# A two-norm displaced convolution with a Hadamard product: whole-batch stages recast as four quarters in a pipeline

**Trace summary.** One profiled execution on the slowest core, in us unless ns is written; L12 is line 12 of the kernel. 1 busy time (PEld: TensorE's weight loads), 2 busy tenths in 40 slices (PEclk: granted clock), 3 DMA queues, 4 the chain that ended last, 5 costly groups with the idle time before them and its releaser, 6 DMA issues.

```text
span 361.2 us, 3084 instructions
## 1 busy us (share of the span) xinstructions
PE 162.4 (45%) x804; PEld 98.4 (27%) x804; DVE 246.9 (68%) x322; ACT 159.2 (44%) x205; POOL 124.9 (35%) x62
## 2 busy tenths in 40 slices
PE   0000004682796890300000008677676776767782
PEld 0000003682796790300000003222222222222230
DVE  1999999771874764100000047999999999899995
ACT  1029994940311200100000078787777777687720
POOL 0000000000521112000000007797979797979750
PEclk9999999995698996555555558698989889898898
DMA  6999999994388974373373300724996566874449
GB/s 227 414 410 409 409 370 355 406 249 102 71 216 216 279 210 122 53 87 44 44 87 44 44 0 17 292 100 186 356 373 248 191 147 198 311 294 181 190 181 360
DMA packets 21545, 76.67 MB, mean 212 GB/s; under 512 B 3824, under 2 KB 3952, under 8 KB 21376
## 3 DMA queue, kind: packets, MB, share of 16 engines
q1 hardware_dynamic: 18992, 69.62, 57.0%
q0 software_dynamic: 1616, 4.78, 4.8%
q10 hardware_dynamic: 912, 2.02, 4.7%
HBM read 46.42 MB, written 29.99 MB: 212 GB/s over the span
## 4 chain that ended last, share of the span: by engine, by line
DMA 25%; DVE 18%; issue 18%; another core or an unknown queue 16%; SPq 9%; ACTq 5%; ACT 5%; PE 2%; DVEq 0%; POOLq 0%
DMA ring<-x_pad 19%; DVE ring L917 9%; DVE parts L260 6%; SPq L267 5%; ACTq L267 5%; ACT blk L513 3%; DMA ring<-x_rows 2%; DMA blk<-x_pad 2%; DMA stat_rows<-blk_stat 2%; ACT parts L546 1%; SPq L271 1%; PE ps L656 1%; DVE blk_half L845 1%; PE ps L573 1%
## 5 line engine op out<-in xcount | busy, mean ns | idle before, releaser
L656 PE MATMUL ps<-parts,had_sb 128*128 128x512 f16 x384 | 101.6, 426 | 101.9 <-DVE parts L260 98.3
L513 ACT ACTIVATE blk<-ring,gn 128x1024 f32<-128x1024 f32 x48 | 58.6, 1230 | 85.4 <-DMA ring<-x_rows 59.9
L656 PEld LDWEIGHTS ps<-parts,had_sb 128*128 128x128 f16 x384 | 39.5, 107 | 163.7 <-DVE parts L260 105.2
L260 DVE TENSOR_TENSOR parts<-blk,parts 128x1024 f16<-128x1024 f32 x33 | 64.1, 1948 | 2.5 <-ACT parts L546 2.5
L917 DVE SCALAR_TENSOR_TENSOR ring<-ps,ring 128x1024 f32<-128x1024 f32 x48 | 57.2, 1210 | 0.0
L249 POOL TENSOR_TENSOR other_a<-blk 128x1024 f32<-128x1024 f32 x8 | 24.2, 3025 | 90.8 <-ACT parts L546 73.4
L253 POOL TENSOR_TENSOR blk<-blk 128x1024 f32<-128x1024 f32 x15 | 48.4, 3224 | 1.2
L582 PE MATMUL ps<-geo_sb,blk 128*128 128x128 f32 x72 | 13.6, 357 | 69.6 <-DMA blk<-x_pad 56.3
L595 PE MATMUL ps<-parts 128*128 128x64 f32 (+4 forms) x306 | 41.3, 301 | 7.3 <-ACT parts L475 6.2
L546 ACT ACTIVATE parts<-blk 128x1024 f16<-128x1024 f32 x40 | 41.2, 1048 | 4.2 <-POOL blk L253 2.8
L595 PEld LDWEIGHTS ps<-parts 128*128 128x128 f32 x306 | 40.7, 216 | 8.1 <-ACT parts L475 6.6
(11 more groups left out here) (105 smaller groups left out, 116.0 us busy)
## 6 DMA issues: line engine op xcount, KB each, us to landing
ring<-x_pad SPq DMA_DIRECT2D x20, 1536.0 KB, 15.3
out<-ring SPq DMA_DIRECT2D x13, 1536.0 KB, 6.3
blk<-x_pad SPq DMA_DIRECT2D x18, 512.0 KB, 8.3
x_rows<-blk POOLq DMA_DIRECT2D x9, 512.0 KB, 4.3
out<-ring SPq DMA_DIRECT2D x9, 512.0 KB, 3.7
ring<-x_rows ACTq DMA_DIRECT2D x5, 384.0 KB
ring<-x_rows SPq DMA_DIRECT2D x4, 384.0 KB
ring<-x_rows SPq DMA_DIRECT2D x9, 128.0 KB
```

The source lines that it names most:

```text
L260: eng.tensor_tensor(parts[:, n % 2, 1, s, :], source, parts[:, n % 2, 0, s, :], ALU.subtract).then_inc(low_done[s], 1)
L513: act.activation(target, ring[:, t, place_of(i), :], ACT.Identity, bias=gn[:, t, i % BATCH, 1:2], scale=gn[:, t, i % BATCH, 0:1]).then_inc ...
L656: last = pe.matmul(sums[:, h, :], had_sb[:, sign, :], parts[:, n % 2, part, s, 512 * h:512 * (h + 1)], start=(at == 0 and part == 0), stop ...
```

**Old kernel.**

| | before |
|---|---|
| time, median of three | 356.97 us |
| profiled execution, span | 361.2 us |
| PE busy | 162.4 us (45%) |
| PE weight load busy | 98.4 us (27%) |
| DVE busy | 246.9 us (68%) |
| ACT busy | 159.2 us (44%) |
| POOL busy | 124.9 us (35%) |
| DMA | 76.67 MB, mean 212 GB/s |

**Reference program.**

```
x: 16 x 384 x 32 x 32 fp32, offset: 48 x 2
x = x + displace(gn(x), offset)      # gn: 32 groups of 12 channels, per batch
x = x + hadamard(gn(x))

displace: channel block f (8 channels) is shifted by round(64 * offset[f]) pixels,
          zero outside, then filtered with a 3 x 3 Gaussian for the part behind the point
hadamard: y = pad(x, 512 channels) @ H512 / sqrt(512), the first 384 channels kept
```

**Modification.** The 16 batches become four quarters of four. Each quarter has its own statistics, group sums, displaced units, store, gather and second norm, and these steps of quarter w+1 are placed between the products of quarter w on each engine. A unit now holds up to four displaced blocks (32 partitions each, 8 channels x 4 batches); its convolution multiplies 32 columns of weights for each block, into 32 partitions of PSUM each. The patched rows return by indirect DMA. In the last stage the second norm's scale is folded into the weights, so tiles a and c are multiplied in fp32 from the ring itself; only tile b is rounded to fp16 and given a remainder. The three outputs of a batch accumulate in one PSUM pair: H(a-b+c) is read out, 2Hb is added for the second, -2Hc for the third. The norm's bias goes through a small product of its own. The ring has 10 places. Cut to its core:

```diff
-RING = 12
+QUARTERS, QUARTER = 4, 4
+RING = 10
+FAST, UNITS, PER_UNIT = 9, 3, 4
+ROWS_OF = (128, 128, 32)
+SLOTS_OF = (4, 4, 1)
+ORDER = (1, 0, 2)
+def dve_tiles(i):
+    return (0, 1) if i < QUARTER else (0,) if i % QUARTER in (0, 3) else ()
...
+            for n in range(BATCH):
+                w, j = n // QUARTER, n % QUARTER
+                store(n, 1)
+                store(n, 0)
+                if j == 2 and w + 1 < QUARTERS:
+                    more_blocks(w + 1)
+                if n >= 1 and n - 1 + RING < BATCH:
+                    load(n - 1 + RING)
+                store(n, 2)
+                if j == 2 and w + 2 < QUARTERS:
+                    fetch(w + 2)
...
+            def gather_rows(q, slots):
+                for k in range(2):
+                    first_place = place_of(QUARTER * q + 2 * k)
+                    for t in range(CT):
+                        pool.indirect_dma_start(
+                            ring[:, t, first_place:first_place + 2, :].rearrange("p b n -> p (b n)"), None,
+                            x1_rows[q][0:BIND * slots, :].rearrange("r (k n) -> (r k) n", k=2), bass.IndirectOffsetOnAxis(index[:, t, k:k + 1], 0),
+                            bounds_check=2 * BIND * slots - 1, oob_is_err=False).then_inc(gathered[t][k], 16)
...
+            def weights(n):
+                q, b = n // QUARTER, n % QUARTER
+                pool.wait_ge(scale_ready, q + 1)
+                if n >= 4:
+                    pool.wait_ge(product_done, CT * (n - 3))
+                pool.tensor_scalar(w_c[:, n % 4, 0, :], geo_of("h"), scale[:, q % 2, 2, b:b + 1], None, ALU.mult)
+                pool.tensor_scalar(w_c[:, n % 4, 1, :], geo_of("h"), scale[:, q % 2, 2, b:b + 1], -2.0, ALU.mult, ALU.mult)
+                pool.tensor_scalar(w_a[:, n % 4, :], geo_of("h"), scale[:, q % 2, 0, b:b + 1], None, ALU.mult).then_inc(weights_ready, 1)
...
+            def high(n, s):
+                q, b = n // QUARTER, n % QUARTER
+                act.wait_ge(scale_ready, q + 1)
+                act.wait_ge(gathered[1 + s][b // 2], 16 * (q + 1))
+                if n >= 2:
+                    act.wait_ge(product_done, CT * (n - 2) + 2 + s)
+                act.activation(parts[:, n % 2, 0, s, :], ring[:, 1 + s, place_of(n), :], ACT.Copy,
+                               scale=scale[:, q % 2, 1 + s, b:b + 1]).then_inc(high_done[s], 1)
...
+            def convolve_strips(slots):
+                for bank in range(2):
+                    for j in range(3 * bank, 3 * bank + 5):
+                        lo = max(4 * j - 1, 16 * bank)
+                        hi = min(4 * j + 5, 16 * bank + 16)
+                        for s, k in enumerate(slots):
+                            last = pe.matmul(summed[32 * s:32 * s + 32, bank, 32 * (lo - 16 * bank):32 * (hi - 16 * bank)],
+                                             flip[:, j, 32 * s:32 * s + 32], conv_w[:, k, lo - (4 * j - 1):hi - (4 * j - 1), :],
+                                             start=(j == 3 * bank), stop=(j == 3 * bank + 4), skip_group_check=True)
+                return last
...
-            operands = (((2, 0), (0, 0)), ((2, 1), (0, 0)), ((2, 0), (1, 0)))
-            for n in range(BATCH):
-                for m in range(CT):
-                    if CT * n + m >= 4:
-                        pe.wait_ge(result_done, CT * n + m - 3)
-                    sums = ps[(CT * n + m) % 4]
-                    for at, (s, sign) in enumerate(operands[m]):
-                        pe.wait_ge(low_done[s], n + 1)
-                        for h in range(2):
-                            for part in range(2):
-                                last = pe.matmul(sums[:, h, :], had_sb[:, sign, :],
-                                                 parts[:, n % 2, part, s, 512 * h:512 * (h + 1)],
-                                                 start=(at == 0 and part == 0), stop=(at == 1 and part == 1))
-                    last.then_inc(product_done, 1)
+            def product_a(n):
+                q, b = n // QUARTER, n % QUARTER
+                pe.wait_ge(weights_ready, n + 1)
+                pe.wait_ge(gathered[0][b // 2], 16 * (q + 1))
+                if n >= 2:
+                    pe.wait_ge(result_done, CT * (n - 1))
+                for h in range(2):
+                    pe.matmul(ps[n % 2][:, h, :], w_a[:, n % 4, :], ring[:, 0, place_of(n), 512 * h:512 * (h + 1)],
+                              start=True, stop=False, skip_group_check=True)
+            def product(n, s, sign, stop):
+                for part in range(2):
+                    if part == 0:
+                        pe.wait_ge(high_done[s], n + 1)
+                    else:
+                        pe.wait_ge(vector_low, n + 1)
+                    for h in range(2):
+                        last = pe.matmul(ps[n % 2][:, h, :], had_sb[:, 128 * sign:128 * (sign + 1)], parts[:, n % 2, part, s, 512 * h:512 * (h + 1)],
+                                         start=False, stop=stop and part == 1, skip_group_check=True)
+                return last
+            def product_c(n, twice):
+                pe.wait_ge(gathered[2][n % QUARTER // 2], 16 * (n // QUARTER + 1))
+                for h in range(2):
+                    last = pe.matmul(ps[n % 2][:, h, :], w_c[:, n % 4, twice, :], ring[:, 2, place_of(n), 512 * h:512 * (h + 1)],
+                                     start=False, stop=True, skip_group_check=True)
+                return last
+            def products_bc(n):
+                product_c(n, 0)
+                product(n, 0, B_MINUS, True).then_inc(product_done, 1)
+            def add_b(n):
+                pe.wait_ge(result_done, CT * n + 1)
+                product(n, 0, B_TWICE, True).then_inc(product_done, 1)
+            def add_c(n):
+                pe.wait_ge(result_done, CT * n + 2)
+                product_c(n, 1).then_inc(product_done, 1)
...
+                if j == 1:
+                    if units:
+                        transposes(g)
+                    add_b(n)
+                    product_a(n + 1)
+                    if units:
+                        convolve(g)
+                    add_c(n)
+                    if units:
+                        transposes(g + 1)
+                    products_bc(n + 1)
+                if j == 2:
+                    if units:
+                        convolve(g + 1)
+                    add_b(n)
+                    if units:
+                        transposes(g + 2)
+                    product_a(n + 1)
+                    if units:
+                        convolve(g + 2)
+                        more_blocks(w + 1)
+                    add_c(n)
+                    products_bc(n + 1)
...
-            for n in range(1, BATCH):
-                low(dve, n, 0, sum_a(n))
-                if n >= 2:
-                    result(n - 1, 1)
-                low(dve, n, 1, last_tile(n))
-                if n >= 2:
-                    result(n - 1, 2)
-                if n + 1 < BATCH and n + 1 not in POOL_LOW:
-                    low(dve, n + 1, 2, middle)
...
+            def add(g):
+                q, u = unit_of(g)
+                rows = ROWS_OF[u]
+                dve.wait_ge(convolved, g + 1)
+                dve.wait_ge(plain_in[u], 16 * SLOTS_OF[u] * (q + 1))
+                dve.tensor_tensor(plain[0:rows, u, :], pixels_of(summed)[0:rows, :], plain[0:rows, u, :], ALU.add).then_inc(x1_ready, 1)
+                dve.wait_ge(x1_ready, g + 1)
+                link(unit_statistics(u, rows))
+                dve.bn_aggr(unit_stat[0:rows, u, :], unit_half[0:rows, u, :, :].rearrange("p h s -> p (h s)")).then_inc(x1_stat, 1)
...
+            def low(n, s):
+                q, b = n // QUARTER, n % QUARTER
+                dve.wait_ge(high_done[s], n + 1)
+                dve.scalar_tensor_tensor(parts[:, n % 2, 1, s, :], ring[:, 1 + s, place_of(n), :], scale[:, q % 2, 1 + s, b:b + 1],
+                                         parts[:, n % 2, 0, s, :], ALU.mult, ALU.subtract).then_inc(vector_low, 1)
+            def result(n, t):
+                q, b = n // QUARTER, n % QUARTER
+                dve.wait_ge(product_done, CT * n + ORDER.index(t) + 1)
+                need(bias_at[q])
+                dve.scalar_tensor_tensor(ring[:, t, place_of(n), :], pixels_of(ps[n % 2]), out_bias[:, q % 2, t, b:b + 1],
+                                         ring[:, t, place_of(n), :], ALU.add, ALU.add).then_inc(result_done, 1)
...
+                if j == 0:
+                    result(n, 1)
+                    if units:
+                        means(q)
+                    result(n, 0)
+                    if units:
+                        spread_means(q)
+                    low(n + 2, 0)
+                    result(n, 2)
+                    if units:
+                        unit_moments(q)
+                        keep_moments(q)
+                        if stats_next:
+                            stats_at[ahead] = take_stats(ahead)
```

(161 more changed lines are left out.)

1291 lines of the change are left out of this document (672 added, 619 removed).

**Effect.** The kernel now needs 8.5% less time.

The changed kernel takes 329.21 us, the median of four runs (325.21 to 332.83), against 356.36 us of the kernel before: a ratio of 0.915, 95% interval 0.905 to 0.925. That is faster, but by 27 us where 72 us were forecast. The profiled execution took 327.53 us, with a span of 325.2 us.

The account below looks back on a forecast made before the run. Bounds: most engines waiting between load and last stage, then VectorE full in the last stage. Opening 89 us, three quarters of 52 us (156), one of 34 us and a last store of 5 us gave 284 us, range 252 to 335 us.

Parts of the forecast that it names:

- the unit work runs between the products: Middle stage of a later quarter runs under the products of an earlier one; 0.87 chance of faster overall.
- The price of a batch: Last stage: fp32 products 5.1 us, fp16 products 2.1 us, one exposed sum; some 8.6 us a batch, 34 us a quarter.
- one exposed sum: Last stage: each result must leave PSUM before the next product adds to it, so about 1.21 us stays exposed.
- An fp32 product of 512 columns: TensorE, six a batch: extended from 268 ns at 64 columns and 382 ns at 160 to about 0.85 us each.
- The fp16 remainder: Last stage: one remainder a batch, no fp32 mixing on GpSimd; near 1.3 us, from 1.95 to 2.72 us before.
- The strips run side by side: A quarter's displaced units: if four strips run side by side, ten steps of 0.4 us make 4 us a unit.
- The rival: Strips one after another: 90 products of about 0.38 us a quarter, lower clock in waits; about 375 us, slower; chance 0.1.
- Transposes and convolutions: A quarter's displaced units: transposes 6 us, convolutions 12 us with strips side by side.
- The waits on VectorE: A quarter's displaced units: named with transposes and convolutions in about 18 us a quarter, without a size of their own.
- The opening: Not overlapped: set-up and load 35, statistics 11, group sums 9, three units 20, second norm, store and gather 14; 89 us.
- what a mixed quarter adds: Three quarters with the next one's unit work: about 18 us on 34 us of products, 52 us each.
- the small fp32 products that sum the groups: Group sums, priced in the opening only: 9 us.

**Why the prediction had the direction right and the size wrong.**

The forecast was 284 us, faster; measured were 329.2 us against 356.4 us, faster by 27 us and not by 72 us.

- **What makes it faster: the unit work runs between the products.** This held. With the same work put in series, the units of a quarter behind the batches of the one before, the kernel took 406.9 us; interleaved it takes 329.2 us. The 78 us are the main cause of the gain; without them the change would have been 14.5% slower than the kernel before. A batch of the last stage cost about the same before and after (8.3 and 8.4 us), so moving work from VectorE to TensorE did not pay by itself; it left VectorE, full in that stage before, room for the units. That this room was needed is argued, as no run interleaved the units with the old last stage. Interleaved, a four-strip convolution took 2.7 us at the full clock of 2.4 GHz (granted 1.00); in series, where TensorE waits between the small steps, the first one took 5.1 us at 1.2 GHz (granted 0.50).
- **The price of a batch held.** Six fp32 products and eight fp16 products with one exposed sum were put at 8.6 us (the terms, 5.1, 2.1 and 1.21 us, add to 8.4). Where nothing else runs, in the last quarter, the products of tile a start at 290.45, 298.88 and 307.31 us, 8.43 us apart. An fp32 product of 512 columns was extended from narrow ones to 0.85 us; four instructions, two products, follow each other in 1.72 us. That was luck in part: the 268 and 382 ns that it was extended from are one instruction's own duration, and a product is two instructions. By busy time the same rows have 0.37 us a product at 64 columns and 0.59 us at 160, and the same straight line from these gives an estimate of 1.4 us. The fp16 remainder, put at 1.3 us once GpSimd no longer worked beside it, took 1.33 us.
- **The strips run side by side, as assumed.** The rival, strips one after another with 375 us, did not come: a unit of four strips took 2.72 us in 80 instructions and a unit of one strip 2.70 us in 20. In the Trainium skill, "TensorEngine Tiling (Array Packing)", section "Theoretical Speedup", a small output dimension of 32 allows up to four times; the trace agrees, with 80 instructions in the time of 20. Transposes and convolutions, put at 6 and 12 us a quarter, took 2.8 and 8.1 us. The waits on VectorE, named in the same sum of 18 us, had been given no time of their own.
- **The opening was close, by errors that offset**: 84.0 us before the first product, put at 89 us. The statistics, put at 11 us behind 35 us of set-up and load, were over when the group sums started at 35.0 us; the units, put at 20 us, took from 45.9 to 72.6 us.
- **The step that failed: what a mixed quarter adds.** A mixed quarter is four batches of products with the next quarter's unit work among them. The unit work was put at 18 us on 34 us of products; the three mixed quarters measured 69.5, 67.5 and 62.7 us, 43.7 us above the three times 52 us. Three terms had been put at nothing. The first is the small fp32 products that sum the groups: the forecast had them once, in the opening, though each quarter repeats them, 36.0 us of TensorE's own stream in the three (10.7 us in the third), and second-norm and result steps on VectorE wait for them. The second is the fall of TensorE's clock: the large products took some 13 us more in the three mixed quarters than in three times the last quarter (37.9, 34.8 and 36.5 us of busy time against 32.0 us), pairs of fp32 products 3.5 to 3.8 us in place of 1.88 us. The third is ScalarE, which the forecast gave no time at all: 34 statistics of two passes of 1.14 us, some of them ahead of the rounding to fp16 that the next batch needs; TensorE waited 3.9 us for the means in the first mixed quarter.
- **They are not separate costs.** With three quarters of the group sums left out the kernel took 318.4 us, with ScalarE's later statistics cut to 32 pixels 322.0 us, with both 308.0 us. Gathering the patched rows early gave 325.1 us, products of constants that filled TensorE's waits and held its clock up 329.2 us. Taken alone these four give 10.8 + 7.2 + 4.1 + 0.0 = 22 us, taken together 33.5 us (295.75 us); by the ratios to the kernel before no single cut is clear of the scatter, while the first two together are (0.866 against 0.915). The trace shows how one hides another: with the group sums cut, TensorE worked 19.5 us less in the mixed quarters and stood idle 9.7 us more, waiting for the means, the shifted pixels, and the weights that GpSimd makes behind the gathers. At a change of quarters, group sums with the second norm, ScalarE's work, and store and gather (5.0 and 9.2 us on the chain) end close to one another, so when one is shortened, the next one holds the products. With all cut, two mixed quarters took 55 us, near the 52 us put.
- **What stays open.** Of the 43.7 us, 28 us went with all the cuts (mixed quarters 199.7 to 171.3 us); the remaining 15 us hold the five statistics that stand ahead of the first mixed quarter the quarter of the group sums that was kept, and the fillers' own time, not measured apart. What the half clock costs by itself is not settled either: with fillers, those products of constants, the mean clock of the mixed quarters rose from 0.82-0.86 to 0.90-0.97 and the time stayed, but fillers take time themselves, and by the ratio to the kernel before some 1.5% was gained, within the scatter. On top of fewer sums and short statistics they gave 5 us by the times and some 11 us by the ratios.

The range, 252 to 335 us, held the time. Its centre was too low, because the sum for a quarter had been made of the large operations alone, at one clock.

**What to carry to other kernels.**

When a stage is split into n parts and run as a pipeline, every step that was done once for all is done n times: list the small steps (group sums, roots), not only the large ones, put them on the in-order stream of the engine that becomes the bottleneck, and list what every other engine does beside them (here ScalarE's statistics). Price the change from one part to the next as the latest of several chains; if they end within a few microseconds of one another, cutting one of them returns only a part of its length (here 19.5 us less work on TensorE shortened the mixed quarters by 9.7 us). To learn what the overlap itself is worth, run the same work in series.

**What the runs showed of the hardware.**

- Small fp32 products cost by the piece: eighteen instructions with 8 columns took 2.07 us and fourteen with 4 columns 1.71 us at the full clock (granted 1.00), 0.12 us an instruction either way, each with its own 128-column weights. In the Trainium skill, "TensorEngine Tiling (Array Packing)", section "Instruction Overhead", very short products are said to take no less than somewhat longer ones; the trace agrees in that 4 and 8 columns cost about the same.
- The same products run slowly when the clock has fallen: the second norm's eighteen took 4.08 us (granted 0.50), and pairs of 512-column fp32 products after such a stretch 3.5 to 3.8 us (granted 0.50 to 0.54, the half clock of 1.2 GHz) in place of 1.88 us. With products of constants put into these stretches the pairs took 1.96 us.
- The indirect gather of a quarter's rows is six issues of about 1.0 us each on GpSimd, and at the first change of quarters 9.2 us pass on the chain until the rows that it needs have landed. The weights of the next batch stand behind these issues on GpSimd; with the sums cut TensorE waited 2.6 us for them there.
